# The first product pair split through GpSimd, the second variant's pairs all split, and gathers chunk by chunk

## The diff under test

For the first pair, VectorE writes the product to a buffer of its own (`raw0`). ScalarE writes its rounded negative to `part0`. TensorE multiplies that with the negated weights (high and low part, `w1_neg`). Then GpSimd adds `raw0` to `part0` in place, which leaves the low part there, and TensorE takes it at the end of the stage. The other three pairs are done as before, with buffers in turn. GpSimd gathers one chunk in each stage, ahead of this add, where it gathered four in a row. Some small buffers share memory, and the DMA scratch is set to 4096.

```diff
@@ -36,8 +36,7 @@
 PAIRS0 = SLO // 2
 PAIRS1 = NS // 2
 PAIRS = PAIRS0 + PAIRS1
-HALVES = (1, 4, 4, 4)
-ODD = 0
+SPLITS = PAIRS1 - 1
 XQR = 4
 ROWS = 2 * F + F // 2
@@ -93,12 +92,14 @@
         hid = sb("hid", [P, 2, 2, C])
         prod = sb("prod", [P, RING, 2, C])
         raw = sb("raw", [P, RAWS, 2, C])
+        raw0 = sb("raw0", [P, 2, C])
+        part0 = sb("part0", [P, 2, C], F32R)
         part_hi = sb("part_hi", [P, SRING, 2, C], F32R)
         part_lo = sb("part_lo", [P, SRING, 2, C], F32R)
 
         prod16 = sb("prod16", [P, HC])
         round16 = sb("round16", [P, HC], F32R)
-        parts16 = sb("parts16", [P, HC], F32R)
+        parts16 = round16
         direct = sb("direct", [P, 2, C])
         h1 = sb("h1", [P, C])
         qprod = sb("qprod", [P, KC, Q4])
...
@@ -336,20 +334,37 @@
                         in_offset=bass.IndirectOffsetOnAxis(ap=rows[:, i:i + 1], axis=0),
                     ).then_inc(s_gather[k][2 * i // NBQ], 16)
 
+            def rest0(g, r):
+
+                c = KC * g + r
+                wait_apart(pool, s_neg0_used, c + 1)
+                pool.tensor_tensor(part0[:], part0[:], raw0[:], ALU.add).then_inc(s_lo0, 1)
+
+            def gather_later(g, k):
+
+                for h in range(2):
+                    wait_apart(pool, s_gather[k][h], 8 * NBQ * g)
+                pool.tensor_copy(rows_now[:, k:k + 1, :], rows_sb[:, bass.ds(KC * g + k, 1), :]).then_inc(s_rows_now, 1)
+                wait_apart(pool, s_rows_now, KC * (g - 1) + k + 1)
+
+                wait_apart(pool, s_store[k % 2], 48 * ((KC // 2) * (g - 1) + k // 2 + 1))
+                gather(g, k, rows_now[:, k, :])
+
+            def stage(g, r):
+                if not isinstance(g, int):
+                    gather_later(g + 1, r - 2)
+                rest0(g, r)
+
             pool.wait_ge(s_rows, 1)
             for k in range(KC):
                 gather(0, k, rows_sb[:, k, :])
-            with pool.Fori(1, NG) as g:
-                for k in range(KC):
-
-                    for h in range(2):
-                        wait_apart(pool, s_gather[k][h], 8 * NBQ * g)
-                pool.tensor_copy(rows_now[:], rows_sb[:, bass.ts(g, KC), :]).then_inc(s_rows_now, 1)
-                wait_apart(pool, s_rows_now, g)
-                for k in range(KC):
-
-                    wait_apart(pool, s_store[k % 2], 48 * ((KC // 2) * (g - 1) + k // 2 + 1))
-                    gather(g, k, rows_now[:, k, :])
+                if k >= 2:
+                    stage(0, k - 2)
+            with pool.Fori(0, NG - 1) as g:
+                for r in range(2, 2 + KC):
+                    stage(g, r)
+            for r in range(2, KC):
+                stage(NG - 1, r)
 
         @block.sync
         def _(sp):
@@ -474,13 +489,22 @@
 
             def round_part(g, r, i):
 
-                n = PAIRS1 * (KC * g + r) + i
+                c = KC * g + r
+                if i == 0:
+
+                    act.wait_ge(s_raw0, c + 1)
+                    if not (isinstance(g, int) and g == 0 and r == 0):
+
+                        act.wait_ge(s_parts0_used, c)
+                    nc.scalar.activation(part0[:], raw0[:], ACT.Copy, scale=-1.0).then_inc(s_neg0, 1)
+                    return
+                n = SPLITS * c + i - 1
+                at = (r + i - 1) % SRING
                 act.wait_ge(s_raw, n + 1)
                 if not isinstance(n, int) or n >= SRING:
 
                     act.wait_ge(s_parts_used, n - SRING + 1)
-                nc.scalar.activation(flat(part_hi, i % SRING, i), flat(raw, i % RAWS, i),
-                                     ACT.Copy).then_inc(s_part_hi, 1)
+                nc.scalar.activation(part_hi[:, at, :, :], raw[:, at, :, :], ACT.Copy).then_inc(s_part_hi, 1)
 
             def copy_z0(g, r, between):
 
@@ -516,7 +540,7 @@
             def copy_z1(g, r):
 
                 c = KC * g + r
-                act.wait_ge(s_parts_used, PAIRS1 * (c + 1))
+                act.wait_ge(s_parts0_used, c + 1)
                 z = z1_banks(g, r)[:].rearrange("p h n -> p (h n)")
                 nc.scalar.activation(direct[0:H, r % 2, :], z[0:H, :], ACT.Relu,
                                      bias=bias_sb[0:H, 1:2]).then_inc(s_direct, 1)
...
@@ -677,6 +701,9 @@
                 dve.tensor_copy(w1_hi[:], w1b_sb).then_inc(s_fold1, 1)
                 dve.wait_ge(s_fold1, 1)
                 dve.tensor_tensor(w1_lo[:], w1b_sb, w1_hi[:], ALU.subtract).then_inc(s_fold1, 1)
+                dve.wait_ge(s_fold1, 2)
+                for j, w in enumerate((w1_hi, w1_lo)):
+                    dve.tensor_scalar(w1_neg[:, j, :, :], w[:, 0:2, :], -1.0, None, ALU.mult).then_inc(s_fold1, 1)
                 dve.wait_ge(s_x4[0], 16 * G4)
                 dve.wait_ge(s_lo_pair0[0], 16 * G4)
                 product(1, 0).then_inc(s_prod, 1)
@@ -702,7 +729,8 @@
 
                 c = KC * g + r
                 s = r % 2
-                n = PAIRS1 * c + i
+                n = SPLITS * c + i - 1
+                at = (r + i - 1) % SRING
                 if i == 0:
                     first = isinstance(g, int) and c == 0
 
@@ -714,18 +742,19 @@
                     dve.wait_ge(s_hi, 16 * G4 * (c + 1))
                 t = 2 * i
                 xs = xs_lo[:, s, t:t + 2, :] if t < SLO else xs_hi[:, t - SLO:t - SLO + 2, :]
-                if not isinstance(n, int) or n >= RAWS:
+                if i == 0 and not (isinstance(g, int) and c == 0):
+
+                    dve.wait_ge(s_parts0_used, c)
+                elif i > 0 and (not isinstance(n, int) or n >= RAWS):
 
 
                     dve.wait_ge(s_part_lo, n - RAWS + 1)
-                    if (i - RAWS) % PAIRS1 == ODD:
-                        dve.wait_ge(s_parts_used, n - RAWS + 1)
                 if isinstance(g, int) and c == 0 and i == 0:
 
                     pair(pairs1(g, r, i), ring1(g, r, i), hid[:, s, 0, :], xs)
                     dve.wait_ge(s_hid, 2)
-                dve.tensor_tensor(raw[:, i % RAWS, :, :], hid[:, s, 1, :].unsqueeze(1).broadcast_to([P, 2, C]),
-                                  xs, ALU.mult).then_inc(s_raw, 1)
+                dve.tensor_tensor(raw[:, at, :, :] if i else raw0[:], hid[:, s, 1, :].unsqueeze(1).broadcast_to([P, 2, C]),
+                                  xs, ALU.mult).then_inc(s_raw if i else s_raw0, 1)
                 before, next1 = after(g, r)
                 if i == (0 if before else PAIRS1 // 2) and next1:
                     parts_16(g, r + 1)
@@ -742,12 +771,14 @@
                     sum_direct(g, r - 1)
                 if r % 2 == 0 and r > 0 and i == 2:
                     layer2(g, r - 2)
+                if i == 0:
+                    return
                 dve.wait_ge(s_part_hi, n + 1)
                 if not isinstance(n, int) or n >= SRING:
 
                     dve.wait_ge(s_parts_used, n - SRING + 1)
-                dve.tensor_tensor(flat(part_lo, i % SRING, i), flat(raw, i % RAWS, i),
-                                  flat(part_hi, i % SRING, i), ALU.subtract).then_inc(s_part_lo, 1)
+                dve.tensor_tensor(part_lo[:, at, :, :], raw[:, at, :, :], part_hi[:, at, :, :],
+                                  ALU.subtract).then_inc(s_part_lo, 1)
 
             def sum_direct(g, r):
 
@@ -822,24 +853,39 @@
             def matmuls_parts(g, r, i):
 
 
-                def product(j, half, w, p, at, ends=False):
-                    return pe.matmul(z1_banks(g, r)[:, half, :], w, p[:, at, j, HC * half:HC * half + HC],
-                                     start=False, stop=ends)
-
-                n = PAIRS1 * (KC * g + r) + i
-                if i == ODD:
-
-                    pe.wait_ge(s_raw, n + 1)
-                    for at in range(halves(i), 4):
-                        product(at // 2, at % 2, w1_odd[:, at // 2, :], raw, i % RAWS)
+                n = SPLITS * (KC * g + r) + i - 1
+                at = (r + i - 1) % SRING
                 pe.wait_ge(s_part_lo, n + 1)
                 for j in range(2):
-                    split = [half for half in range(2) if 2 * j + half < halves(i)]
                     for w, p in ((w1_hi, part_hi), (w1_hi, part_lo), (w1_lo, part_hi)):
-                        for half in split:
-                            last = product(j, half, w[:, 2 * i + j, :], p, i % SRING,
-                                           i == PAIRS1 - 1 and j == 1 and w is w1_lo)
+                        for half in range(2):
+                            last = pe.matmul(z1_banks(g, r)[:, half, :], w[:, 2 * i + j, :],
+                                             p[:, at, j, HC * half:HC * half + HC], start=False, stop=False)
                 last.then_inc(s_parts_used, 1)
+
+            def product0(g, r, w, j, stop):
+
+                for half in range(2):
+                    last = pe.matmul(z1_banks(g, r)[:, half, :], w, part0[:, j, HC * half:HC * half + HC],
+                                     start=False, stop=stop)
+                return last
+
```

(49 more changed lines are left out.)

## The program it belongs to

```python
def cin(x, Ws, bs):                     # x: 512 x 32 fields x 32
    h, directs = x, []
    for i, (W, b) in enumerate(zip(Ws, bs)):   # W0 128 x (32*32), W1 128 x (64*32), W2 1 x (64*32)
        O, H = W.shape[0], h.shape[1]
        z = einsum('bhd,bmd,ohm->bod', h, x, W.reshape(O, H, 32))
        z = relu(z + b[None, :, None])
        if i < 2:
            h, direct = z[:, :O // 2, :], z[:, O // 2:, :]
        else:
            direct = z
        directs.append(direct)
    return concatenate(directs, axis=1).sum(-1)

e = stack([tbl_f[ids[:, f]] for f in range(32)], axis=1)
h = concatenate([cin(e, (W0, W1, W2), (b0, b1, b2)), dense_ctx], axis=1)
h = relu(h @ W_top1 + b_top1)
h = relu(h @ W_top2 + b_top2)
y = h @ W_top3
```

## The kernel as it stood

| | before |
|---|---|
| median of 3 runs | 596.38 us (595.76 to 597.28) |
| the profiled execution's own time | 597.25 us |
| its span in the trace | 595.1 us |
| TensorE busy | 566.0 us (95%) |
| VectorE busy | 524.7 us (88%) |
| ScalarE busy | 279.3 us (47%) |
| GpSimd busy | 235.4 us (40%) |
| VectorE's idle time from 200 to 480 us | before `part_lo` 3.1, `prod` 1.6, `parts` 5.1 us |

### Its profile

One profiled execution on the slowest core, in us unless ns is written; L12 is line 12 of the kernel. 1 busy time (PEld: TensorE's weight loads), 2 busy tenths in 40 slices (PEclk: granted clock), 3 DMA queues, 4 the chain that ended last, 5 costly groups with the idle time before them and its releaser, 6 DMA issues.

```text
span 595.1 us, 5900 instructions
## 1 busy us (share of the span) xinstructions
PE 566.0 (95%) x1760; PEld 301.7 (51%) x1760; DVE 524.7 (88%) x306; ACT 279.3 (47%) x244; POOL 235.4 (40%) x135
## 2 busy tenths in 40 slices
PE   0758999999999999999999999999999999999998
PEld 0214555555464545555464545555464545555554
DVE  1449999999999989999999989999999989999932
ACT  0052656373726446373726446373727446273323
POOL 5775888885886545180825445000000000000000
PEclk9789999999999999999999999999999999999999
DMA  7677746547282736556272736546271736304000
GB/s 216 185 256 229 246 154 223 174 138 257 67 277 77 263 116 207 183 164 227 73 260 81 258 116 220 169 158 226 78 250 72 256 110 217 144 1 141 0 1 0
DMA packets 32497, 96.56 MB, mean 162 GB/s; under 512 B 9361, under 2 KB 19281, under 8 KB 28514
## 3 DMA queue, kind: packets, MB, share of 16 engines
q1 hardware_dynamic: 24482, 89.22, 45.0%
q10 hardware_dynamic: 3904, 5.06, 2.8%
q0 software_dynamic: 4096, 2.11, 2.2%
HBM read 91.11 MB, written 5.24 MB: 162 GB/s over the span
## 4 chain that ended last, share of the span: by engine, by line
PE 87%; DMA 3%; DVE 3%; ACT 2%; issue 2%; SPq 1%; POOL 0%; DVEq 0%; ACTq 0%
PE z_ps L817 49%; PE z_ps L826 31%; DVE prod L643 1%; PE z0b_ps L817 1%; ACT hid L496 1%; DMA x_fields_first<-gathered 1%; DMA gathered<-in_table,rows_sb 1%; DMA xs_lo<-x_fields_first 1%; PE z_ps L856 1%; PE q_ps L893 1%; DVE raw L727 1%; SPq L309 1%; PE z_ps L966 1%; POOL gathered L334 0%; PE z0b_ps L904 0%
## 5 line engine op out<-in xcount | busy, mean ns | idle before, releaser
L817 PE MATMUL z_ps<-prod,w_sb 128*128 128x512 f32 x736 | 331.0, 596 | 6.8 <-DVE prod L643 6.5
L334 POOL DMA_INDIRECT gathered<-in_table,rows_now x96 | 193.5, 2015 | 103.1 <-DMA x_fields<-gathered 74.2
L817 PEld LDWEIGHTS z_ps<-prod,w_sb 128*128 128x128 f32 x736 | 138.9, 190 | 157.1 <-issue 146.0
L482 ACT ACTIVATE part_hi<-raw 128x512 fp32r<-128x512 f32 (+1 forms) x64 | 101.8, 1590 | 74.7 <-DVE raw L727 74.2
L749 DVE TENSOR_TENSOR part_lo<-raw,part_hi 128x512 fp32r<-128x512 f32 (+1 forms) x64 | 120.7, 1885 | 8.1 <-ACT part_hi L482 7.6
L496 ACT ACTIVATE hid<-z_ps,bias_sb 32x1024 f32<-32x1024 f32 (+1 forms) x90 | 99.6, 1107 | 58.6 <-PE z_ps L856 43.8
L826 PE MATMUL z_ps<-part_hi,w_hi 128*128 128x512 f32 x208 | 89.1, 503 | 0.0
L643 DVE TENSOR_TENSOR prod<-hid,xs_lo 128x2048 f32<-128x2048 f32 x32 | 73.0, 2283 | 3.2 <-ACT hid L496 3.2
L727 DVE TENSOR_TENSOR raw<-hid,xs_lo 128x2048 f32<-128x2048 f32 x32 | 73.1, 2283 | 2.2 <-ACT hid L496 2.2
L727 DVE TENSOR_TENSOR raw<-hid,xs_hi 128x2048 f32<-128x2048 f32 x32 | 73.2, 2288 | 0.1
L643 DVE TENSOR_TENSOR prod<-hid,xs_hi 128x2048 f32<-128x2048 f32 x32 | 73.1, 2284 | 0.0
(11 more groups left out here) (75 smaller groups left out, 207.2 us busy)
## 6 DMA issues: line engine op xcount, KB each, us to landing
xs_hi<-x_fields SPq DMA_DIRECT2D x60, 512.0 KB, 5.9
xs_lo<-x_fields SPq DMA_DIRECT2D x56, 512.0 KB, 6.1
x<-x_fields SPq DMA_DIRECT2D x60, 128.0 KB
x<-x_fields SPq DMA_DIRECT2D x30, 256.0 KB, 7.0
x_fields<-gathered SPq DMA_DIRECT2D x30, 128.0 KB, 6.0
xs_hi<-x_fields_first SPq DMA_DIRECT2D x8, 256.0 KB, 5.6
xs_lo<-x_fields SPq DMA_DIRECT2D x8, 256.0 KB, 4.2
xq<-x_fields SPq DMA_DIRECT2D x60, 32.0 KB, 5.3
```

The costliest lines, as they stand in the source:

```text
L334: pool.indirect_dma_start(out=gathered[:, k, i, :], out_offset=None, in_=table, in_offset=bass.IndirectOffsetOnAxis(ap=rows[:, i:i + 1], a ...
L482: nc.scalar.activation(flat(part_hi, i % SRING, i), flat(raw, i % RAWS, i), ACT.Copy).then_inc(s_part_hi, 1)
L817: last = pe.matmul(out[:, half, :], weights[j], prod[:, at, j, HC * half:HC * half + HC], start=start and j == 0, stop=stop and j == 1)
```

## Timing with the edit

The edit cost 13.3% of the run time.

The changed kernel takes 675.63 us (median of 4 runs, 673.65 to 679.0), against 596.50 us for the kernel before. The ratio is 1.133, 95% interval 1.130 to 1.137: it is slower by 79 us, on the side that was forecast but above the range of 600 to 656 us.

What follows compares the result with a forecast made beforehand. TensorE was taken to bound the steady state, VectorE almost as full; with the add's hold VectorE needs 36.0 us a chunk against 33.2, 2.8 more, 45 us in all, giving 641 us, range 600 to 656.

Steps and rivals of the forecast that it cites:

- the side that was forecast: Whole kernel: slower than before, chance 0.78; faster had 0.18 and within 0.3% had 0.04.
- GpSimd's add holds VectorE: GpSimd's add in each chunk: its long read of two operands would hold VectorE, taken as 4.6 us.
- The length of the hold: GpSimd's 128x2048 add: one to two and a half times VectorE's 2.28 us, 2.3 to 5.7 us, taken as 4.6.
- its idle time of 1.2 us a chunk: VectorE in steady state: idle about 9.8 us in the 280 us shown, some 1.2 us a chunk.
- 33.2 - 1.2 - 0.6 + 4.6 = 36.0 us: VectorE per chunk: old chunk less idle time and low part, plus the hold; 36.0 us against TensorE's 32.7.
- 2.8 were forecast: Each chunk: 2.8 us more than before, 45 us in all.
- TensorE's saving of 0.5 us a chunk: First pair on TensorE: three full-precision halves become split ones, saving 3 x 0.16 = 0.5 us a chunk, 7.7 in sixteen.
- 0.86 us a half: First pair on TensorE: cost of a full-precision half, read from six records that took 2.74 us.
- if nothing held VectorE: Strongest opposing case: GpSimd's add waits in gaps, only TensorE's 7.7 us shows, 589 us; faster had chance 0.18.
- the add's own length would be hidden: GpSimd in each chunk: the add has most of the chunk to finish, so its own length is hidden.
- the gathers fit: GpSimd in each chunk: the gathers still fit beside the add.

## Looking back

### Why the direction was right and the size was wrong

- **The main cause: GpSimd's add holds VectorE.** It was forecast that the add would keep VectorE from working, since GpSimd's gathers were seen to wait for VectorE's operations. That is what happened: in 13 of the 16 chunks of the changed kernel one product takes 6.6 to 6.7 in place of 2.28 us, from the turn of the add to 2.2 us behind its end, and in the other three another operation is held. With the add left out the kernel took 604.8 us, so it costs 70.8 of the 79.1 us; VectorE's time in holds is some 68 us. The Trainium skill, "SBUF — State Buffer" (Who interferes with whom), says that a VectorE instruction with two SBUF inputs contends with a GpSimd instruction that reads SBUF, and not with one that only writes it. The runs agree on both: with two memsets of the same tile in its place, 3.8 us of GpSimd work, VectorE stayed at 2.28 us and the kernel took 603.6 us.
- **The length of the hold was sized right.** It was taken as 4.6 us, from a wide bracket of 2.3 to 5.7 us, and measured 4.4 us. The Trainium skill, "GPSIMD Engine Reference" (Elementwise — side-by-side cycle accounting), has 4,497 ns for such an add of 2048 f32 elements; the trace agrees with about 4.4 us.
- **The step that failed: VectorE would use up its idle time of 1.2 us a chunk and then set the pace by its own sum, 33.2 - 1.2 - 0.6 + 4.6 = 36.0 us.** A steady chunk took 38.3 us (498.1 us in 13). In the changed kernel's chunk from 313.31 to 351.30 us VectorE's own time, the hold included, is 35.8 us, as forecast, but it waits 0.91 + 0.57 + 0.20 + 0.53 = 2.2 us more, where nothing was to be left. The pace is that of a loop through three engines: from the end of layer 0 on TensorE 15.5 us pass in ScalarE's copies and rounding, VectorE's low part, the held product and the next one; then TensorE works 22.5 us until it has ended the next layer 0. The largest of VectorE's waits, 0.91 us, is for the single buffer of the first product, which stays in use until the stage's end; the others hang on buffers two deep or on ScalarE. Whether deeper buffers would take these waits away was not run.
- **Where the missing 34.6 us lie (641 forecast, 675.6 measured).** The 13 steady chunks took 4.9 us more each than before where 2.8 were forecast, which makes 27.5 us. The time from the next-to-last stage to the last took 44.3 us where it had been 34.4, 7.1 us beyond the forecast; without the add it was 38.3 us.
- **A term that was left out: TensorE's clock.** In that chunk TensorE waited 3.9 us for the product behind the held one, and after that the granted clock was 0.77 and 0.89, a mix of 2.4 and 1.2 GHz, which made eight records 1.6 us longer. With filler matmuls in the wait the clock stayed at 1.00 and the kernel took 662.7 us, so at least 12.9 us of the loss came by way of the clock.
- **TensorE's saving of 0.5 us a chunk was sized right, but it would not have shown in this order.** The first pair's matmuls took 6.81 us before, and without the add they took 5.41 + 0.93 = 6.34 us. (The forecast's 0.86 us a half is not a third of the 2.74 us that it was read from, which is 0.91; the saving came out as forecast all the same.) It was forecast that, if nothing held VectorE, the kernel would take 589 us. Without the add it took 604.8 us, more than the 596.5 us before. The change puts four matmuls (0.93 us) at the end of the stage. The chain through ScalarE and VectorE from layer 0 to the fourth pair takes 18.6 us, and TensorE had only 17.9 us to do in that time. Also the single buffer of the first product was not free before the stage's end, so that VectorE waited 6.15 us and TensorE 4.75 us at the start of the last stage. With these four matmuls ahead of the fourth pair, and still without the add, the kernel took 589.0 us.
- **The sum.** 596.5 us before; 7.5 less by the rest of the change, in the main TensorE's 0.5 us a chunk (589.0); 15.8 more by the place of the low part's matmuls (604.8); 70.8 more by GpSimd's add (675.6), for which the forecast had 52 us (641 less 589). The three are worth this in this order; the add with the other place was not run, so how the clock, the loop and the place share the 18.8 us that the add cost beyond its forecast stays open.
- **It was forecast that the add's own length would be hidden, and the gathers fit.** Both held: in one chunk the low part was ready at 331.6 us and used at 350.1 us, and GpSimd had issued its last gather by 351.9 us and was idle for 12.2 us before the next add.

### What to carry to other kernels

An idle engine is no free engine: before work is moved to GpSimd, look whether its instructions already keep step with VectorE's in the trace, and price a move of reading work as time taken from VectorE, here 4.4 us for an operation that VectorE does in 2.2 us itself. When two engines are nearly full and the buffers between them are two deep or single, add a delay to the loop that runs through them, not to one engine's sum, and count what TensorE's clock loses behind the wait. And a saving on the bounding engine shows only if the same window between two hand-overs still holds more work than the chain through the other engines; moving its work out of that window takes the saving back.

### What the runs showed of the hardware that was not expected

- The exclusion goes by whole instructions, but not strictly in turn. In most chunks, as in the one shown, the add waited some 1.1 us for VectorE's running operation, held the next one for 4.4 us, and then GpSimd's copy of 128x8 integers took 2.29 us, until the product that had waited for the add was done. In two of the 16 chunks, where the add was issued 0.8 us before VectorE's running operation ended, two more VectorE products went ahead of it at 2.29 us each, and it began only where VectorE paused (its record is 9.59 us long). In one other chunk it came as late, 0.8 us, and had the next turn (5.22 us), so what decides the turn stays open.
- More work made the changed kernel faster: 48 matmuls whose result nobody reads brought it from 675.6 to 662.7 us, with the mean granted clock at 0.977 in place of 0.939.
- Time in which an instruction is held counts as busy time: the 6.68 us of the held product are VectorE's busy time, and no wait is shown ahead of it. Only the two means of one line, 2.29 and 4.06 us for the same shape, give it away.
